# Weighing one tile later, projecting heads in pairs, a mixing stage without GpSimd, and a first norm whose zero matmuls wait for no load

## The edit

- In the first norm the zero matmuls no longer stand behind the load of the averaging matrix; only the small matmul waits for it.
- In both attentions the weighing of a tile comes one step later; in the last 11 steps the second half of the scores is computed from the other copy of the operands, in the other 64 rows of the array, for which the last two heads' shift is transferred twice; GpSimd divides two heads into one tile, which VectorE transposes back once, into a narrower store of outputs; three of the four pairs are projected inside the last steps.
- In the mixing stage GpSimd's seven elementwise passes, and its difference behind the convolution, go to VectorE; the sum of each denominator goes to TensorE (through PSUM); the convolution is cut into 2, 1 and 15 taps around those sums; the leaky unit is one VectorE operation; the reciprocal root behind the turning is computed once for both halves.
- The second layer's projection weights are loaded later.

```diff
-    def tensor(self, pe, group, unused):
+    def tensor(self, pe, group, unused, group_avg_in=None):
         keep_clock(pe, self.warm, unused, self.warmth[0])
+        if group_avg_in is not None:
+            pe.wait_ge(*group_avg_in)
         pe.wait_ge(self.chan_done, self.turn + 1)
         pe.matmul(group, self.group_avg, self.moments[:], start=True, stop=True).then_inc(self.group_done, 1)
         keep_clock(pe, self.warm, unused, self.warmth[1])
...
-STEPS = UNITS + LEAD + 4
+STEPS = UNITS + LEAD + 5
...
+PROJECT_FROM = UNITS - CHUNKS + LEAD + 3
...
-    return k - LEAD - 1 if 0 <= k - LEAD - 1 < UNITS else None
+    return k - LEAD - 2 if 0 <= k - LEAD - 2 < UNITS else None
...
+
+        def shifts_of(h):
+
+            return 2 if (h + 1) * CHUNKS - 1 + LEAD >= UNITS else 1
+
+        def shift_count(h):
+            return sum(shifts_of(g) for g in range(h % 2, h + 1, 2))
 
         def high_rows(t, h):
...
-                        pe.wait_ge(shift_in[h % 2], (h // 2 + 1) * DMA_INC)
-                ins = pe.matmul(scores[u % 2][:, i, :], high_rows(1, h)[:, c * P:(c + 1) * P],
-                                high_rows(0, h)[:, half(i)], start=True, stop=True)
+                        pe.wait_ge(shift_in[h % 2], shift_count(h) * DMA_INC)
+
+                rows = low_rows if i == 1 and u + LEAD >= UNITS else high_rows
+                ins = pe.matmul(scores[u % 2][:, i, :], rows(1, h)[:, c * P:(c + 1) * P],
+                                rows(0, h)[:, half(i)], start=True, stop=True)
                 if i == HALVES - 1:
                     ins.then_inc(S["scores_done"], 1)
...
+            def project(pair, j):
+
+                if j == 0:
+                    pe.wait_ge(S["normed"], pair + 1)
+                rows = slice(32 * j, 32 * j + PAIR_DIM)
+                return pe.matmul(banks[0:C, j, QUARTER:], proj[rows, pair % 2, pair // 2, :],
+                                 out_pairs[rows, pair, :], start=(pair == 0 and j < RING), stop=(pair == PAIRS - 1),
+                                 skip_group_check=True)
...
-                norm.tensor(pe, ring[0][0:C, 0:2], pv[:])
+                norm.tensor(pe, ring[0][0:C, 0:2], pv[:], group_avg_in)
...
-            do("tensor before the projection", pe)
-            pe.wait_ge(S["exp_done"], UNITS)
-            for h in range(HEADS):
-                pe.wait_ge(S["normed"], h + 1)
-                for j in range(QUARTERS):
-                    rows = slice(32 * j, 32 * j + HEAD_DIM)
-                    ins = pe.matmul(scores[j // 2][0:C, j % 2, 0:QUARTER], proj[rows, h % QUAD * QUADS + h // QUAD, :], out_heads[rows, h, :],
-                                    start=(h == 0), stop=(h == HEADS - 1), skip_group_check=True)
+                if k == PROJECT_FROM:
+                    do("tensor before the projection", pe)
+                    pe.wait_ge(S["ring_taken"], turn_item(UNITS) + 1)
+                if 0 <= k - PROJECT_FROM < 2 * (PAIRS - 1) and (k - PROJECT_FROM) % 2 == 0:
+                    for j in range(QUARTERS):
+                        project((k - PROJECT_FROM) // 2, j)
+
+            ins = None
+            for j in range(QUARTERS):
+                ins = project(PAIRS - 1, j)
             ins.then_inc(S["projected"], 1)
...
-            def turn_back(h):
-                dve.wait_ge(S["divided"], h + 1)
-                dve.transpose(out_heads[:, h, :], turned[h % 2][:]).then_inc(S["normed"], 1)
+            def turn_back(pair):
+                dve.wait_ge(S["divided"], 2 * (pair + 1))
+                dve.transpose(out_pairs[:, pair, :], two_heads[pair % 2][:]).then_inc(S["normed"], 1)
...
-                ended = k - LEAD - CHUNKS
+                ended = k - LEAD - CHUNKS - 1
                 h, at = divmod(ended, CHUNKS)
...
-                if at == 2 and 0 <= h < HEADS:
-                    turn_back(h)
+                if at == 2 and 0 <= h < HEADS and h % 2 == 1:
+                    turn_back(h // 2)
...
-                heads = turned[h % 2][:].rearrange("p (b r) -> p b r", r=32)[:, :, 0:HEAD_DIM]
+                if h % 2 == 0 and h >= 4:
+                    pool.wait_ge(S["normed"], h // 2 - 1)
                 pool.wait_ge(S["inv_done"], h + 1)
-                pool.tensor_tensor(heads, heads, inv[h % 2][:].unsqueeze(2).broadcast_to([P, QUARTER // 32, HEAD_DIM]),
+                pool.tensor_tensor(by_block(two_heads[h // 2 % 2])[:, :, h % 2 * HEAD_DIM:(h % 2 + 1) * HEAD_DIM],
+                                   by_block(turned[h % 2])[:, :, 0:HEAD_DIM],
+                                   inv[h % 2][:].unsqueeze(2).broadcast_to([P, QUARTER // 32, HEAD_DIM]),
                                    ALU.mult).then_inc(S["divided"], 1)
...
+                if shifts_of(h) == 2:
+                    sp.dma_start(low_rows(0, h)[PRODUCT_ROWS:ALL_ROWS].bitcast(F32), shift[h % 2][:].bitcast(F32)).then_inc(shift_in[h % 2], DMA_INC)
...
+EARLY_TAPS = 2
...
+        ps_den = [regions[2], regions[0]]
...
+            def convolve(first, last):
+
+                for n in range(first, last):
+                    i, t = divmod(n, 9)
+                    dy, dx = divmod(t, 3)
+                    rows = xhat[:, i * H // 2 + dy:(i + 1) * H // 2 + dy, dx:dx + W]
+                    ins = pe.matmul(ps_conv[0:C, i, :].rearrange("p (y x) -> p y x", x=W), weights["conv"][:, t, :], rows,
+                                    start=(t == 0), stop=(t == 8), skip_group_check=True)
+                    if t == 8:
+                        ins.then_inc(S["conv_done"], 1)
+
+            def added(out, term, first):
+
+                for i in range(HALVES):
+                    ins = pe.matmul(out[0:C, i, :], const["ident"][0:C, 0:C], term[:, half(i)], start=first, stop=not first,
+                                    skip_group_check=True)
+                return ins
+
+            pe.wait_ge(S["v_out"], 1)
+            convolve(0, EARLY_TAPS)
             pe.wait_ge(D["peak_done"][1], 1)
             pe.wait_ge(S["ku_out"], 1)
             less(ps_f2[1], after(peak, 1)).then_inc(D["f2_arg"][1], 1)
...
             product(ps_r, weights["r"]).then_inc(S["r_done"], 1)
-            pe.wait_ge(S["v_out"], 1)
-            for i in range(HALVES):
-                for t in range(9):
...
-            ins.then_inc(S["conv_done"], 1)
-
             pe.wait_ge(D["f2_done"][1], 1)
             pe.wait_ge(S["ln_g_in"], 1)
             pe.matmul(ps_small[0:C, 0, 0:C], const["chan_centre"], turn_mix[:, C:], start=True, stop=True)
...
+            for d in (1, 0):
+                pe.wait_ge(D["e2_done"][d], 1)
+                added(ps_den[d], e2[d], True)
+                pe.wait_ge(D["den_link"][d], 1)
+                added(ps_den[d], den[d], False).then_inc(D["den_done"][d], 1)
+                if d == 1:
+                    convolve(EARLY_TAPS, EARLY_TAPS + 1)
+            convolve(EARLY_TAPS + 1, HALVES * 9)
+            pe.wait_ge(S["gate_done"], 1)
             for i in range(HALVES):
                 pe.wait_ge(S["h_done"], i + 1)
...
+            def take_conv(i):
+
+                act.wait_ge(S["conv_done"], i + 1)
+                act.activation(conv[:, half(i)], ps_conv[0:C, i, :], ACT.Identity, bias=cols["bn_b"],
+                               scale=cols["bn_scale"]).then_inc(S["conv_out"], 1)
...
+            act.wait_ge(D["den_done"][0], 1)
+            act.activation(den[0][:], whole(ps_den[0]), ACT.Copy).then_inc(D["den_done"][0], 1)
...
+            dve.wait_ge(S["ku_out"], 1)
+            dve.tensor_tensor(ahead[:], before(peak, 1)[0:C], ku[:], ALU.subtract).then_inc(D["ahead_done"][1], 1)
+
+            def scan_bb(d):
                 dve.wait_ge(D["f1_done"][d], 1)
                 dve.wait_ge(D["f2_done"][d], 1)
                 scan(bb, d, f1[d][:], f2[d][:], 0.0, ALU.mult, ALU.add).then_inc(D["bb_done"][d], 1)
-            def summed(d):
-
+                dve.wait_ge(S["v_out"], 1)
+                dve.tensor_tensor(f2v[d][:], f2[d][:], v[:], ALU.mult).then_inc(D["f2v_done"][d], 1)
+
+            def scan_aa(d):
+                dve.wait_ge(D["f2v_done"][d], 1)
+                scan(aa, d, f1[d][:], f2v[d][:], 0.0, ALU.mult, ALU.add).then_inc(D["aa_done"][d], 1)
+
+            def weigh_bb(d):
                 dve.wait_ge(D["bb_done"][d], 1)
                 dve.wait_ge(D["e1_done"][d], 1)
                 dve.tensor_tensor(den[d][:], e1[d][:], before(bb, d), ALU.mult).then_inc(D["den_link"][d], 1)
+
+            def weigh_aa(d):
                 dve.wait_ge(D["aa_done"][d], 1)
                 dve.tensor_tensor(num[d][:], e1[d][:], before(aa, d), ALU.mult).then_inc(D["num_link"][d], 1)
                 dve.wait_ge(D["e2_done"][d], 1)
-                dve.wait_ge(D["den_link"][d], 1)
-                dve.tensor_tensor(den[d][:], den[d][:], e2[d][:], ALU.add).then_inc(D["den_done"][d], 1)
-
-            for d in range(DIRECTIONS):
-                dve.wait_ge(D["f2v_done"][d], 1)
```

(108 more changed lines are left out.)

75 lines of the change are left out of this document (31 added, 44 removed).

## The computation

```python
def attention(x, w_qkv, b_qkv, w_proj, b_proj):      # layers 0 and 1, 8 heads of 12 channels
    q, k, v = heads(w_qkv @ x + b_qkv)               # layer 1: k, v from x sampled at learnt offsets
    return w_proj @ (softmax(q @ k.T * scale) @ v) + b_proj

def wkv_scan(w, u, k, v):                            # layer 2, forwards and backwards over 1024 pixels
    def step(carry, kv):
        aa, bb, pp = carry
        kt, vt = kv
        ww = u + kt
        p = jnp.maximum(pp, ww)
        e1 = jnp.exp(pp - p); e2 = jnp.exp(ww - p)
        y = (e1 * aa + e2 * vt) / (e1 * bb + e2)
        ww2 = pp + w
        p2 = jnp.maximum(ww2, kt)
        f1 = jnp.exp(ww2 - p2); f2 = jnp.exp(kt - p2)
        return ((f1 * aa + f2 * vt, f1 * bb + f2, p2), y)
...
# layer 2: x + gamma_g * (Wo @ layernorm(r * (y_fwd + y_bwd) / 2)) + gamma_s * leaky(batchnorm(conv3x3(x)))
# layer 3: depthwise convolutions of 13x13 and 3x3 and a scaled copy, summed
```

## Baseline

| what | us |
|---|---|
| time, median of 3 runs (lowest to highest) | 409.3 (407.92 to 409.43) |
| the profiled execution, its time | 410.19 |
| its span, slowest core (fastest core) | 408.3 (403.7) |
| PE / DVE / ACT / POOL busy | 356.7 / 314.5 / 207.5 / 73.7 |
| DVE busy between 84 and 94 us | 9.90 of 10 |
| end of the peak scans' arguments, DVE | 327.46 |
| a peak scan, DVE (x2) | 2.30, 2.21 |
| a scan of the states in the chain of waits | 2.17 to 4.38 |
| the gate's clipping, DVE | 2.82 |
| the 18 taps of the convolution, PE, from 334.37 | 15.61 |
| turning by matmuls, PE, from 366.77 | 5.46 |
| granted PE clock, 357 to 366 and 366 to 376 us | 0.50 and 0.63 |

### Profiler output for the unedited kernel

How to read it: one execution, slowest core, us unless ns; L and a number is a source line. 1 busy time by engine, 2 the same in 40 slices (tenths; PEclk the granted TensorE clock), 3 DMA queues, 4 the chain that set the end, 5 groups by cost and what they waited for, 6 DMA issues and landing times. The chain is left out here.

```text
span 408.3 us, 7259 instructions; the slowest of 8 cores (403.7 to 408.3 us)
## 1 busy us (share of the span) xinstructions
PE 356.7 (87%) x2955; PEld 169.1 (41%) x2955; DVE 314.5 (77%) x561; ACT 207.5 (51%) x251; POOL 73.7 (18%) x87
## 2 busy tenths in 40 slices
PE   4999999999999999998999999999997899309893
PEld 1455333333333453564554333333333333106593
DVE  2676999999971538786768999999515799997892
ACT  1353678777777124302516787777772393062311
POOL 6950000000000000282000000000003095802000
PEclk9999999999999699999999999999997899757999
DMA  7198000000010010000980000000001999900001
GB/s 182 38 234 181 2 1 3 2 1 2 3 29 2 2 39 2 0 1 2 226 188 0 2 2 1 2 3 1 3 2 29 114 116 131 74 0 1 2 5 40
DMA packets 42657, 17.02 MB, mean 42 GB/s; under 512 B 38240, under 2 KB 39872, under 8 KB 42624
## 3 DMA queue, kind: packets, MB, share of 16 engines
q1 hardware_dynamic: 42288, 16.29, 24.7%
q10 hardware_dynamic: 336, 0.27, 0.2%
HBM read 6.96 MB, written 0.68 MB: 19 GB/s over the span
## 5 line engine op out<-in xcount | busy, mean ns | idle before, releaser
L447 DVE TENSOR_REDUCE l_maxima<-l_ring 128x1 f32<-128x512 f32 x256 | 163.0, 678 | 15.2 <-PE l_ring L287 13.8
L422 ACT ACTIVATE l_probs<-l_scores 128x1024 f32<-128x1024 f32 x128 | 131.3, 1026 | 59.2 <-PE l_scores L309 59.2
L321 PE MATMUL l_pv<-l_probs,v_ext_sb 128*32 128x256 f32 x1024 | 81.8, 391 | 4.5 <-ACT l_weighed L416 3.4
L287 PE MATMUL l_ring<-k_swapped_sb,q_swapped_sb 64*128 64x512 f32 x128 | 51.4, 461 | 0.0
L287 PE MATMUL l_ring<-k_stack_sb,q_stack_sb 64*128 64x512 f32 x128 | 50.3, 457 | 0.7 <-DVE k_stack_sb L441 0.7
L309 PE MATMUL l_scores<-q_swapped_sb,k_swapped_sb 64*128 64x512 f32 x128 | 49.3, 452 | 0.0
L309 PE MATMUL l_scores<-q_stack_sb,k_stack_sb 64*128 64x512 f32 x128 | 48.2, 448 | 0.0
L523 POOL TENSOR_TENSOR l_turned<-l_turned,l_inv 128x96 f32<-128x96 f32 x16 | 5.6, 350 | 221.5 <-DVE l_inv L478 221.5
L321 PEld LDWEIGHTS l_pv<-l_probs,v_ext_sb 128*32 128x32 f32 x1024 | 20.6, 107 | 49.0 <-ACT l_probs L422 45.1
L309 PEld LDWEIGHTS l_scores<-q_swapped_sb,k_swapped_sb 64*128 64x128 f32 x128 | 19.6, 184 | 26.9 <-issue 26.0
L309 PEld LDWEIGHTS l_scores<-q_stack_sb,k_stack_sb 64*128 64x128 f32 x128 | 19.3, 184 | 27.1 <-issue 26.4
(11 more groups left out here) (253 smaller groups left out, 494.1 us busy)
## 6 DMA issues: line engine op xcount, KB each, us to landing
toeplitz_sb<-taps_rows SPq DMA_DIRECT2D x4, 1152.0 KB, 22.1
q_swapped_sb<-q_stack_sb SPq DMA_DIRECT2D x16, 256.0 KB, 5.4
k_swapped_sb<-k_stack_sb SPq DMA_DIRECT2D x16, 256.0 KB, 5.8
w_conv_sb<-conv SPq DMA_DIRECT2D x1, 432.0 KB, 7.5
x_quads_sb<-xhat_sb SPq DMA_DIRECT2D x4, 96.0 KB
out<-x_sb SPq DMA_DIRECT2D x2, 192.0 KB, 2.1
w_sb<-w SPq DMA_DIRECT2D x2, 144.0 KB, 5.1
proj_sb<-proj SPq DMA_DIRECT2D x8, 36.0 KB
```

The costliest lines, as they stand in the source:

```text
L287: pe.matmul(ring[r % RING][:], low_rows(0, h)[:, c * P:(c + 1) * P], low_rows(1, h)[:, half(i)], start=True, stop=True).then_inc(S["ring_f ...
L321: ins = pe.matmul(pv[32 * j:32 * j + 32, 0:QUARTER], v_ext[:, c, h, :], probs[:, u % PROBS, j * QUARTER:(j + 1) * QUARTER], start=(c == 0) ...
L422: act.activation(probs[:, u % PROBS, :], scores[u % 2][:].rearrange("p i n -> p (i n)"), ACT.Exp).then_inc(S["exp_done"], 1)
L447: ins = dve.tensor_reduce(maxima[:, h % 2, c, i:i + 1], ring[r % RING][:], AX.X, ALU.max)
```

## Timing with the edit

Change in run time: -3.2%.

| what | before | after |
|---|---|---|
| time, median of 4 runs | 409.37 us | 396.33 us |
| ratio to before, 95% interval | | 0.968 (0.9645 to 0.9718) |
| span, slowest core (fastest) | 408.3 (403.7) | 394.9 (390.1) |
| PE / DVE / ACT / POOL busy, slowest core | 356.7 / 314.5 / 207.5 / 73.7 | 355.2 / 304.4 / 205.2 / 46.9 |

The kernel is 13.0 us faster, 5.1 us above the 391.2 us that were predicted and inside the range.

What follows compares the result with a forecast made beforehand. Bounds: the first norm's chain, VectorE then the TensorE-ScalarE loop in the attentions, VectorE's dependent chain in the mixing stage. Savings of 3.1 + 6.2 + 8.8 = 18.1 us gave 391.2 us, range 387 to 397.

Steps and rivals of the forecast that it cites:

- Mixing stage, predicted 8.8 us: Mixing stage: VectorE's chain without GpSimd reaches the Newton step 7.6 us sooner, plus 1.2 us for turning and merged norm chain.
- The row that the prediction read as alone: Mixing stage: an add of 1.21 us taken as running alone, against 3.36 us for a like product beside GpSimd.
- The other 1.2 us of the term: Behind the Newton step: 1.2 us more gained, taken with the merged norm chain and TensorE's clock perhaps kept up.
- the hope that the convolution would keep TensorE's clock up: Mixing stage: the convolution, now placed between, may keep TensorE's clock up for the turning; within the 1.2 us.
- The strongest counter-case: Mixing stage: passes stay at 3.3 us without GpSimd, giving 422 us; chance of ending slower by over 0.5%: 0.03.
- the smaller losses that were named: Mixing stage and tail: the convolution delaying the denominators, and the transfers at the tail; no size given.
- First norm, predicted 3.1 us: Start: without the wait for a load, the zero matmuls end near 5.2 us and the norm comes 3.1 us sooner.
- Attentions, predicted 6.2 us: Both attention layers: 3.1 us saved in each, from VectorE before the last maxima and from the last steps.
- The term for VectorE: Attentions, up to the last maxima: three turn-backs fewer on full VectorE, 0.43 us each, save 1.3 us a layer.
- The term for the last steps: Attentions, last dozen steps: ScalarE bounds the loop, saving 12 x 0.2 = 2.4 us, less 0.6 for the second shift transfer.

## Afterwards

### Why the prediction was right in the whole and wrong in the attentions

**The main cause of the gain** is that no GpSimd pass runs beside VectorE's passes in the mixing stage. The stage's change alone made the kernel before 9.8 us faster (399.6 us); seven GpSimd passes with a result that nobody reads, added to the kernel after, stretched the way from the first scan of the stage (the peak scan) to the start of the reciprocal's refinement (the Newton step) from 35.7 to 49.1 us and cost 14.1 us. Put beside GpSimd again, a VectorE product of 1.2 us took 3.3 and a scan of 2.3 took 4.4, each about one GpSimd pass (2.35 us alone) longer, while a product with one operand in PSUM stayed at 1.2. The balance closes by an estimate from the rows of the kernel before: seven of VectorE's passes there were 14.0 us longer together than alone; the seven that it took over cost 8.0 (1.14 from start to start), the two sums that TensorE took from it save 2.3, and 14.0 - 8.0 + 2.3 = 8.3 us, of 8.55 measured. The Trainium skill, in "SBUF — State Buffer", section "SBUF: two separate sides", says that a VectorE instruction in a two-port mode or with two SBUF inputs, and a GpSimd instruction that reads SBUF, take a shared pair of ports under a lock that is held for the whole instruction, so that the other one blocks. The trace agrees: the passes take turns, and the product whose second operand is in PSUM is free of it. The gate's clipping has one SBUF operand and was held up all the same (0.68 to 2.83 us); by that rule it ran in a two-port mode, which no run here shows.

**Mixing stage, predicted 8.8 us, measured 9.8.** The prediction took four scans and fifteen passes at the durations that they have without GpSimd and summed them to 29.5 us; it was 28.6, which makes 8.6 of gain instead of 7.6. The convolution did fit in TensorE's free time. This was the largest term, and it was right because the row of an unstretched pass stood in the same trace. The row that the prediction read as alone (an add of 1.21 us at 346.94) wasn't quite: a GpSimd pass started 0.15 us after it. VectorE had come first and kept its pace; the product at 358.52, with GpSimd idle, took the same 1.21. The other 1.2 us of the term, for the turning of the result by matmuls and the norm behind it, came out at 1.2, but the hope that the convolution would keep TensorE's clock up came true only in part: behind it TensorE was idle for 2.1 us, and the second half of the turning ran at half clock (2.93 us for eight matmuls, 1.54 for the first eight), so the turning gave 0.7 us. The strongest counter-case, passes that stay at 3.3 us for another reason, didn't occur. Neither did the smaller losses that were named, a convolution that delays the denominators and transfers at the tail.

**First norm, predicted 3.1 us, measured 2.3 at the norm's result and 1.3 at the first exponential.** The 3.1 us were read from the slowest core, where the small matmul did come 3.0 us sooner (9.71 to 6.68); the other cores had waited less for the load. The step that failed is the silent one that the eleven zero matmuls behind the small one run as fast as before. In the kernel before they followed the nine ahead without a pause, at 0.22 to 0.29 us each. Now the nine start 3.4 to 4.7 us sooner but end at 5.2 us, and 0.7 to 1.8 us of idleness follow until the moments are there. Behind it four of the eight cores ran the eleven at 0.36 to 0.42 us each from start to start, though the granted clock reads 1.00 in that window, so that only the durations tell it. On the two slowest of those cores the first exponential came at 41.9 and 42.1 us, later than the 40.9 of one of them before. With four zero matmuls more in the gap no core ran at half pace, the mean came 0.95 us sooner and the cores lay within 1.0 us (3.4 without them). Two other kernels with the same gap had means that were only 0.2 us later than this, so the size of the gain isn't settled. The slowest core sets the time, so a state that only some cores meet costs in full.

**Attentions, predicted 6.2 us, measured 3.3.** The term for VectorE (three transpositions fewer, 1.3 us a layer) gave 0.8: a transposition costs 0.36 us from start to start, not 0.43, which makes 1.1, and the rest isn't explained. The term for the last steps (1.8 us a layer: no more 0.20 us of wait ahead of each exponential, less 0.6 for the second transfer) is the one that failed: they became 0.37 us shorter. Its mechanism was right, since with the projections behind the loop and both halves of the scores from the same rows again, the 0.20 us came back (1.54 us a layer). What the sum put at nothing was the cost of projecting three pairs inside the loop, where TensorE has no room: 0.57 us for a weighing, 0.43 for scores and 0.62 for a pair are 1.62 us in a step in which ScalarE needs 1.03. With the projections behind the loop the last steps were 1.24 us a layer shorter (so 1.6 us below before, near the 1.8), the way from the last exponential to the add another 0.5 us, and the whole kernel took 391.0 us, 5.3 us less (about 0.75 of it ahead of the first exponential, by chance). Behind the loop three pairs cost nothing, since TensorE waits there 2.1 us for the last head's copy, transposition, division and transposition.

**Given back elsewhere.** Emptying the wait behind attention 1's loop had a second price that the prediction didn't name: the projection had filled it before. On three of eight cores the sampling stage behind it took 0.9 to 2.0 us longer, with a granted clock of 0.50 (1.2 GHz) on the core that was looked at; with the projections put back in the wait, all eight took 51.2 us. The Trainium skill, in "TensorE: Matmul & The Clock Gate", section "Part 1: The HAM clock gate (the "warmup" mystery)", says that the array is throttled by default and activity releases it. The core at 0.50 agrees: kept busy, it stood at 0.66 in the next 4 us and at 1.00 after them. But another core was at 1.00 behind the same idle 2.13 us, and with the scores from one side three cores stayed at 0.50 for some 20 us of TensorE work without a pause; there the measurement decides. The depthwise convolution's stretch took 0.65 us more, and did so in every kernel with the new attentions, but not with the mixing stage alone. Its chain has stops in which TensorE waits for nothing that the profile shows, 0.25 us each on core 0 and 0.8 on core 6, the slowest. They account for it: most cores had two of them before and three or four after, and the distances over 0.2 us between its 576 small matmuls sum to 1.15 us a core before and 1.89 after. What causes the stops stays open and wasn't tried.

**The later weighing** had no price of its own in the forecast. Moved back alone, in the kernel with the projections behind the loop, it cost 5.8 us, of which 2.0 us a layer lie in the stretch bound by VectorE, because ScalarE's copy of a head then holds TensorE up and the ring of maxima runs dry. As VectorE's transposition filled that hole before the change, this is not what the later weighing earned over the kernel before; that difference wasn't isolated.

**The sum of the misses.** Against the 18.1 us forecast, the mixing stage gave 1.0 more; the first norm gave 1.8 less by the first exponential, the attentions 2.9 less, and 1.5 were given back elsewhere: 12.9 us by the marks. The range of 387 to 397 us held, but none of the losses that used it up had been named.

### What to carry to other kernels

Look at what each engine's passes cost alone and beside GpSimd before work is handed over to spread the load: here seven GpSimd passes took about 8 us of work off VectorE and lengthened its other passes by 14. Don't move work out of a wait into a loop whose engine has no slack: what hid for nothing behind the loop cost 0.6 us a time inside it. Count a stretch of idle TensorE as a risk of a lower clock on some cores, and remember that the slowest core is the time.

### What the runs showed of the hardware

- An idle stretch of 2.1 us on TensorE was followed by 1.2 GHz (granted clock 0.50) on one core and 2.4 GHz (1.00) on another of the same execution. Behind the first idle stretch, of 1.6 and 1.5 us, zero matmuls of 512 columns took 0.44 us on one core and 0.23 on another, with the granted clock at 1.00 in the rows of both.
- Three cores of one kernel stayed at 1.2 GHz (0.50) for some 20 us while TensorE was busy 4.00 of every 4 us.
- VectorE and GpSimd take turns by whole instructions: beside GpSimd a clipping of 96x1024 with one SBUF operand went from 0.68 to 2.83 us, a product with two from 1.21 to 3.32 and a scan from 2.28 to 4.44, each longer by about one GpSimd pass (2.35 alone), and GpSimd's passes from 2.35 to 3.2 or 4.2. A product with one operand in PSUM stayed at 1.22.
- Among 576 small matmuls TensorE stopped two to four times a core for 0.2 to 1.0 us, with nothing in the profile that it waits for.
- Two 512-column score matmuls in different halves of the rows took 0.43 us together until the weighing could start, and 0.66 us one after the other in the same half.
